# Attention block on one core: the scaling of the probabilities moves from DVE to ACT, and the transpositions to the next pair's time

**Profile.** How to read it: one execution, slowest core, us unless ns; L and a number is a source line. 1 busy time by engine, 2 the same in 40 slices (tenths; PEclk the granted TensorE clock), 3 DMA queues, 4 the chain that set the end, 5 groups by cost and what they waited for, 6 DMA issues and landing times.

```text
span 2003.8 us, 26887 instructions
## 1 busy us (share of the span) xinstructions
PE 1997.3 (100%) x8766; PEld 1645.4 (82%) x8766; DVE 1608.5 (80%) x2844; ACT 786.1 (39%) x1207; POOL 20.8 (1%) x41
## 2 busy tenths in 40 slices
PE   9999999999999999999999999999999999999999
PEld 6888888888888888888888888888888888888887
DVE  7787888878888788787878888788887888878872
ACT  3234435244352443425334253443434434244340
POOL 0000000000000000000000000000000000000000
PEclk9999999999999999999999999999999999999999
DMA  4452634436254463534625445263443625446243
GB/s 168 162 195 105 220 117 157 157 126 223 94 172 138 145 216 120 156 132 150 205 110 179 148 135 187 105 220 115 151 163 124 222 95 171 140 144 218 79 150 103
DMA packets 182697, 306.58 MB, mean 153 GB/s; under 512 B 16784, under 2 KB 147856, under 8 KB 174480
## 3 DMA queue, kind: packets, MB, share of 16 engines
q1 hardware_dynamic: 181232, 303.12, 44.9%
q10 hardware_dynamic: 1440, 3.15, 0.4%
HBM read 201.34 MB, written 104.86 MB: 153 GB/s over the span
## 4 chain that ended last, share of the span: by engine, by line
PE 99%; ACTq 0%; DVE 0%; ACT 0%; issue 0%
PE ps L429 33%; PE ps L431 33%; PE ps L430 33%; PE ps L684 1%; ACTq L872 0%; ACTq L868 0%; DVE tv_lo L1338 0%; ACT L876 0%; ACTq L870 0%; DVE blocks_in L1168 0%; ACT tv_hi L876 0%
## 5 line engine op out<-in xcount | busy, mean ns | idle before, releaser
L429 PE MATMUL ps<-up_hi,tv_hi 128*128 128x512 f32 x1024 | 398.3, 389 | 0.0
L430 PE MATMUL ps<-up_lo,tv_hi 128*128 128x512 f32 x1024 | 398.3, 389 | 0.0
L431 PE MATMUL ps<-up_hi,tv_lo 128*128 128x512 f32 x1024 | 398.3, 389 | 0.0
L769 ACT ACTIVATE up_hi<-blocks_in 128x1024 fp32r<-128x1024 f32 x128 | 135.7, 1060 | 271.0 <-DMA blocks_in<-scratch 270.9
L430 PEld LDWEIGHTS ps<-up_lo,tv_hi 128*128 128x128 f32 x1024 | 192.2, 188 | 40.0
L431 PEld LDWEIGHTS ps<-up_hi,tv_lo 128*128 128x128 f32 x1024 | 192.2, 188 | 39.9
L429 PEld LDWEIGHTS ps<-up_hi,tv_hi 128*128 128x128 f32 x1024 | 192.2, 188 | 39.8
L789 ACT ACTIVATE tv_hi<-x_in 128x512 fp32r<-128x512 f32 x120 | 75.4, 633 | 318.2 <-DVE x_in L964 197.7
L429 PE MATMUL ps<-ms_hi,x_hi 128*128 128x512 f32 x512 | 199.2, 389 | 0.0
L430 PE MATMUL ps<-ms_lo,x_hi 128*128 128x512 f32 x512 | 199.2, 389 | 0.0
L431 PE MATMUL ps<-ms_hi,x_lo 128*128 128x512 f32 x512 | 199.2, 389 | 0.0
(11 more groups left out here) (171 smaller groups left out, 3369.6 us busy)
## 6 DMA issues: line engine op xcount, KB each, us to landing
scratch<-blocks_out SPq DMA_DIRECT2D x512, 128.0 KB, 3.4
blocks_in<-scratch SPq DMA_DIRECT2D x128, 512.0 KB, 3.7
x_in<-x SPq DMA_DIRECT2D x62, 512.0 KB, 5.0
res<-x SPq DMA_DIRECT2D x64, 256.0 KB, 3.6
blocks_in<-x SPq DMA_DIRECT2D x64, 256.0 KB, 3.7
out<-res SPq DMA_DIRECT2D x64, 256.0 KB, 2.6
out<-blocks_in SPq DMA_DIRECT2D x64, 256.0 KB, 2.5
ms_hi<-sum_parts SPq DMA_DIRECT2D x15, 1024.0 KB, 5.5
```

Of the source, the lines that this page charges most:

```text
L429: nc.tensor.matmul(acc, left_hi, right_hi, start=start, stop=False, skip_group_check=adds)
L430: nc.tensor.matmul(acc, left_hi, right_lo, start=False, stop=False, skip_group_check=adds)
L431: return nc.tensor.matmul(acc, left_lo, right_hi, start=False, stop=stop, skip_group_check=adds)
L769: nc.scalar.activation(pt_tile(up_hi, n), fetched(n), ACT.Copy).then_inc(s_pthi, 1)
```

**Timings so far.**

- time, median of 3 runs: 2005.34 us (2005.11 to 2005.67)
- profiled execution, its time / its span: 2005.62 us / 2003.8 us
- TensorE matmuls, busy: 1997.3 us (100%), granted clock 1.0
- DVE busy: 1608.5 us (80%)
- ACT busy: 786.1 us (39%)
- GpSimd busy: 20.8 us (1%)
- DMA engines, queue of the kernel's transfers: 44.9%

**Reference program.**

```python
def _L0_conv_ref(x, gn_gamma, gn_beta, wq, bq, wk, bk, wv, bv, wp, bp):
    B, C, H, W = x.shape                                  # 16, 512, 32, 32, float32
    residual = x
    xn = group_norm(x, gn_gamma, gn_beta)                 # 32 groups, eps 1e-6
    q = conv1x1(xn, wq, bq).reshape(B, C, H * W)
    k = conv1x1(xn, wk, bk).reshape(B, C, H * W)
    v = conv1x1(xn, wv, bv).reshape(B, C, H * W)
    scale = C ** (-0.5)
    energy = jnp.einsum('bci,bcj->bij', q, k) * scale
    attn = jax.nn.softmax(energy, axis=-1)
    out = jnp.einsum('bij,bcj->bci', attn, v).reshape(B, C, H, W)
    out = conv1x1(out, wp, bp)
    return out + residual
```

**Change tried.** ACT multiplies each tile of probabilities by its rows' reciprocals (a new `normalise`) in place of DVE's `tensor_scalar`. In the body of images 1 to 15 the scalings of a pair's two tiles stand on ACT in the next pair's time, between the copy into `s125_buf` and the copy into `s1_buf`. The transpositions on DVE move with them: each pair's first one now stands behind `e11` of the next pair, the second behind `e12`. In image 0 the scaling stands right behind its exponent.

```diff
+            def normalise(b, n):
+                act.wait_ge(s_inv, NT * b + n + 1)
+                nc.scalar.activation(prob[:, n % 2, :], prob[:, n % 2, :], ACT.Copy,
+                                     scale=row_inv[:, n % 2:n % 2 + 1]).then_inc(s_scaled, 1)
+
...
# ACT, image 0
                 exponent(0, 0)
+                normalise(0, 0)
...
                 for n in range(1, 4):
                     exponent(0, n)
+                    normalise(0, n)
...
# ACT, images 1 to 15
                 for p in range(1, PAIRS):
                     if p >= 2:
                         copy_s125(b, p - 1)
+                        normalise(b, 2 * p - 4)
+                        normalise(b, 2 * p - 3)
+                        copy_s1(b, p)
                         if p >= 3:
                             split_pt(b, 2 * p - 6)
-                        copy_s1(b, p)
                     if p >= 3:
                         split_pt(b, 2 * p - 5)
                     copy_s12(b, p)
                     exponent(b, 2 * p - 2)
                     exponent(b, 2 * p - 1)
                 copy_s125(b, PAIRS - 1)
+                normalise(b, 4)
+                normalise(b, 5)
                 split_pt(b, 2)
                 split_v(b, 0)
                 split_pt(b, 3)
                 exponent(b, NT - 2)
                 split_v(b, 1)
                 split_pt(b, 4)
+                normalise(b, NT - 2)
                 exponent(b, NT - 1)
                 split_v(b, 2)
+                normalise(b, NT - 1)
                 split_pt(b, 5)
...
# DVE, inverse(b, n)
                 nc.vector.reciprocal(row_inv[:, n % 2:n % 2 + 1], row_sum[:, n % 2:n % 2 + 1]).then_inc(s_inv, 1)
-                dve.wait_ge(s_inv, NT * b + n + 1)
-                nc.vector.tensor_scalar(prob[:, n % 2, :], prob[:, n % 2, :], row_inv[:, n % 2:n % 2 + 1], None,
-                                        ALU.mult).then_inc(s_scaled, 1)
...
# DVE, images 1 to 15
                 for p in range(1, PAIRS):
                     e22(b, p - 1)
+                    e11(b, p)
+                    if p >= 2:
+                        transpose_blocks(b, 2 * p - 4)
+                    e12(b, p - 1)
                     if p >= 3:
                         split_pt(b, 2 * p - 6)
-                    e11(b, p)
-                    e12(b, p - 1)
                     if p >= 2:
                         transpose_blocks(b, 2 * p - 3)
                     if p >= 3:
                         split_pt(b, 2 * p - 5)
                     e21(b, p - 1)
                     inverse(b, 2 * p - 2)
-                    transpose_blocks(b, 2 * p - 2)
                     inverse(b, 2 * p - 1)
                 e22(b, PAIRS - 1)
+                transpose_blocks(b, 4)
                 split_pt(b, 2)
                 transpose_blocks(b, 5)
...
                 inverse(b, 6)
+                split_pt(b, 4)
                 transpose_blocks(b, 6)
-                split_pt(b, 4)
                 inverse(b, 7)
```

More of the change, by code:

```diff
@@ L812, in first @@
                 exponent(0, 4)
+                normalise(0, 4)
                 split_pt(0, 2)
                 exponent(0, 5)
+                normalise(0, 5)
                 split_pt(0, 3)
                 exponent(0, 6)
+                normalise(0, 6)
                 split_pt(0, 4)
                 exponent(0, 7)
+                normalise(0, 7)
                 split_v(0, 0)
```

**Effect.** Change in run time: +2.4%.

The kernel after takes 2055.44 us (2050.68 to 2056.74) against 2005.38 us for the kernel before beside it: 50.1 us slower, ratio 1.0245 (95% interval 1.0235 to 1.0255). That lies above the range that was predicted.

A forecast was written before the change was run, and what follows sets the result against it. TensorE, busy 1997.3 of 2003.8 us, was taken to bound the kernel; a new wait of 1.7 us in each of 15 images, 25 us, with image 0 hiding its own, gave 2030 us, range 2012 to 2047.

The forecast's parts named there:

- e11: DVE's E11 sum, not a run: forecast to end near 1304.75, with tile 0's transposition ending near 1305.95.
- TensorE sets the time, and the change cannot gain: Whole kernel: TensorE busy 1997.3 of 2003.8 us, waiting next to nothing; only whether the new order makes it wait matters.
- The later transpositions make tile 1 late, and the first to suffer is the copy into `res`: Images 1 to 15: tile 1's data land at 1318.0, 3 us later; ACT's split then delays pair 3's copy to 1319.6.
- the two spills: DMA queue, one tile after the other: tile 0's spill starts at 1306.0, tile 1's at 1310.1.
- 1.5 us of waiting per image, 2.3 with slower DMAs, 1.7 taken: TensorE at the product beginning at 1318.05, whose copy ends at 1319.6; 1.7 us in each of 15 images, 25 us.
- 4.1 us from a spill: DMA queue: spill to fetch put at 3.6 and 4.1 us; tile 1's spill at 1310.1, its fetch at 1314.2.
- The 0.4 us from a fetch to the next spill: DMA queue, between one tile's fetch and the next tile's spill: 0.4 us, cited to rows 2.
- A wait costs its own length and nothing more: TensorE, images 1 to 15: the loss was only the wait, 1.7 us per image, 25 us in all.
- The strongest way to the other side: Pair-2 transpositions start some 2 us earlier, tile 1 lands by 1316.4, waits hide: 2005.3 us; same 0.11, faster 0.01.
- The slack that was to hide the wait: Ahead of the product that needs the copy into res: 2 us in which every wait hides if tile 1 lands by 1316.4.

**Why the direction was right and the size wrong.**

The main cause: the change starts each pair's transpositions later, the spills and fetches follow one another on one queue, and so tile 1 of every image but the first lands after the moment at which ACT should copy a partial sum into `res`. ACT takes its instructions in order and sits idle for 4.04 us at tile 1's split; TensorE waits for the copy behind it in all 15 images, 33.1 us together, and in 10 of them its granted clock then falls to half for some 3.4 us. With the first transposition of each pair moved ahead of the sum (`e11`) that it had been put behind, and all else as changed, the kernel took 2010.3 us in place of 2055.4.

- **TensorE sets the time, and the change cannot gain: right.** It was busy 1997.3 of 2003.8 us before. The 90 us that DVE lost bought nothing.
- **The later transpositions make tile 1 late, and the first to suffer is the copy into `res`: right.** TensorE waited for just that copy, 15 times, and for nothing else but 1.3 us at the start. The forecast's times hold to within 0.1 us as far as tile 1's spill: it had the two spills at 12.05 and 7.95 us ahead of the moment at which TensorE needs the copy (the start of product 5, 1318.05), and they began 11.95 and 7.86 us ahead. The Trainium skill, "TensorE: Matmul & The Clock Gate", section "Architectural detail: the array is 16× 32×32, not 1× 128×128", says that ScalarE (ACT) and VectorE (DVE) take their queues strictly in order; the trace agrees: ACT stood 4.04 us at the split of tile 1 and copied into `res` only at 1351.54, though product 6, for whose sum that copy is, had ended near 1347.3.
- **1.5 us of waiting per image, 2.3 with slower DMAs, 1.7 taken: too small.** The step was the time from tile 1's spill to its fetch. It was taken as 4.1 us from a spill that had begun 1.4 us after the fetch ahead of it. After the change the spill follows that fetch at 0.45 us, and it took 4.88 us; these 0.8 us are what 1.5 lacks to the 2.28 measured in that image. The 0.4 us from a fetch to the next spill, which the forecast used beside the 4.1, is not in the rows that it names: the trace of before has it at the tile behind them (1311.14 to 1311.59), and the spill that begins there took 4.81 us to its fetch, with nothing changed yet. With the wait filled by throwaway matmuls, so that only its length counted, the kernel stood 35.7 us above before, 2.4 us per image; the forecast had 25 us in all.
- **A wait costs its own length and nothing more: wrong, and this put the time outside the range.** There was no term for TensorE's clock. In 10 of the 15 images the granted clock fell to 0.50 soon after the wait and stayed there some 3.4 us, at 1.6 us each. The same wait filled with throwaway matmuls left the mean clock at 1.0 and took 2040.9 us, which is 14.5 us less and inside the range. The same page of the Trainium skill, section "Part 1: The HAM clock gate (the "warmup" mystery)", says that the clock has only the two levels, 1.2 and 2.4 GHz; the trace agrees, with 0.50 in one stretch of 2 us and 1.00 in the next.
- **The strongest way to the other side, transpositions that start 2 us earlier so that every wait hides: not met by the change, and true in the main.** With the first transposition of each pair put ahead of `e11` it began 2.2 us earlier; no wait was left that the profile lists, and the time was 2010.3 us, 0.23% above before, not the 2005.3 forecast for this case. The slack that was to hide the wait is 1.5 us by the forecast's own rows (the copy into `res` ended at 1316.52, product 5 began at 1318.05), not 2.

The sum then reads: with the new order alone, and DVE scaling, 24.9 us. ACT's scalings hold up the first transposition by a further 0.75 us per image (with the new order alone it began 13.96 us before product 5 was due, after the change 13.21 us), and with the clock kept up the loss is 35.7 us, so about 10.8 us more. The fallen clock adds 14.5 us. Together that is 50.2 us, as it must be: the parts are differences from one kernel to the next. What bears them out is the trace of the kernel after alone, with 33.1 us of waiting and some 16 us in ten stretches at half clock. The clock's part showed only in the kernel with the longest waits.

What failed among the reasons behind it: with tile 1's split taken from ahead of the copy into `res` and put behind the last pair's copies, the kernel was expected at 2005 to 2009 us and took 2022.7. The late tiles then made ACT wait 3.68 us at the split of tile 6, and the splits of V behind it were late for the output stage. In the kernel after these tiles are as late (tile 6's split begins 26.7 us after product 5 was due, against 26.8), so the wait for `res` had only hidden this one.

**What to carry to other kernels.**

When a stage is moved later off the bottleneck engine, follow its data through the queue to the first in-order engine that waits for it, and ask which instruction of the critical path stands behind that wait; the engine's busy share (ACT at 45%) says nothing of it. Take the time of a queued transfer from rows in which the queue is as full as it will be. And price a new wait on TensorE twice: its length, and what matmuls behind it can lose at the lower clock (here 1.6 us in 10 of 15 images).

**What the hardware showed beyond that.**

In the kernel after the granted clock fell behind waits of 2.0 to 2.4 us (by starts) in 10 images. In the other five the waits were 1.7 to 2.4 us and it stayed at 1.0, so the length of the wait alone does not decide; what does was not tried. In the kernel with the new order alone, where DVE scales, TensorE waited 15 times for 1.2 to 1.9 us, and the clock's mean stayed at 1.0. Nine throwaway matmuls in the wait kept it up too.

The same four spills of 128 KB took 3.64 us to their fetch on an empty queue and 4.7 to 4.9 us when the fetch ahead of them had been issued 0.45 us earlier (4.88 us in the kernel after, 4.81 before, 4.72 with the new order alone). What slows them was not tried.
